# Reordering a pipelined two-layer graph kernel: GpSimd order, a shorter cosine, earlier slots and VB, one exponential

## The edit

On GpSimd, YW0 (`zero_rows`) and XB (`biased_input`) come ahead of the one-hot marks, and the cutoff ends the step. The cosine polynomial has degree five in place of six in the squared distance, with other coefficients, and its dependent phases go from ten to seven: the factor `live` (one or zero) enters through `base` in the middle, and the last drain is gone. On VectorE `slots` and `slot_values` run ahead of the third P and of `compare`. On ScalarE the exponential E is one instruction over all four banks, VB is copied ahead of the second softplus, and the gaussians come ahead of the second bias copy. On TensorE the third scatter and the zero rows come ahead of ow2 and of the output product.

```diff
--- before.py
+++ after.py
@@ -61,6 +61,8 @@
 MAGIC = 1.5 * 2.0 ** 23
 
 COS = [(-1.0) ** k * (math.pi / 10) ** (2 * k) / math.factorial(2 * k) for k in range(7)]
+NEAR = [0.9999999997791541, -0.04934802136928899, 0.00040587091547618164,
+        -1.3352119493761967e-06, 2.349370685284555e-09, -2.439593198759758e-12]
 
 GRAPH_OF = [0, 0, 0, 0, 0, 0, 1, 1, 1, 1, 1, 1]
 
@@ -132,6 +134,7 @@
         lines = sb("lines", [N, 3, SLOTS])
         acc = sb("acc", [N, SLOTS])
         live = sb("live", [N, SLOTS])
+        base = sb("base", [N, SLOTS])
 
 
         YT = sb("YT", [N, YS, 2 * G, C + TAB])
@@ -381,22 +384,20 @@
                 nc.gpsimd.drain()
                 nc.gpsimd.tensor_tensor(usq2[:], usq[:], usq[:], ALU.mult)
                 for k in range(3):
-                    nc.gpsimd.tensor_scalar(lines[:, k, :], usq[:], COS[2 * k + 1], COS[2 * k], ALU.mult, ALU.add)
+                    nc.gpsimd.tensor_scalar(lines[:, k, :], usq[:], NEAR[2 * k + 1], NEAR[2 * k], ALU.mult, ALU.add)
                 nc.gpsimd.drain()
-                nc.gpsimd.tensor_scalar(acc[:], usq2[:], COS[6], None, ALU.mult)
+                nc.gpsimd.tensor_tensor(acc[:], lines[:, 2, :], usq2[:], ALU.mult)
+                nc.gpsimd.tensor_tensor(base[:], lines[:, 0, :], live[:], ALU.mult)
                 nc.gpsimd.drain()
-                for k in (2, 1, 0):
-                    nc.gpsimd.tensor_tensor(acc[:], acc[:], lines[:, k, :], ALU.add)
-                    nc.gpsimd.drain()
-                    if k:
-                        nc.gpsimd.tensor_tensor(acc[:], acc[:], usq2[:], ALU.mult)
-                        nc.gpsimd.drain()
-                nc.gpsimd.tensor_tensor(acc[:], acc[:], acc[:], ALU.mult)
+                nc.gpsimd.tensor_tensor(acc[:], acc[:], lines[:, 1, :], ALU.add)
+                nc.gpsimd.drain()
+                nc.gpsimd.tensor_tensor(acc[:], acc[:], usq2[:], ALU.mult)
+                nc.gpsimd.drain()
+                nc.gpsimd.tensor_tensor(acc[:], acc[:], base[:], ALU.add)
                 nc.gpsimd.drain()
                 for g in range(2):
                     after(pool, oh_ready[g], n - RING)
-                nc.gpsimd.tensor_tensor(RC[:, n % RING, :], acc[:], live[:], ALU.mult).then_inc(s["rc_ready"], 1)
-                nc.gpsimd.drain()
+                nc.gpsimd.tensor_tensor(RC[:, n % RING, :], acc[:], acc[:], ALU.mult).then_inc(s["rc_ready"], 1)
 
             def output(n):
                 pool.wait_ge(s["shift_ready"], n + 2)
@@ -410,14 +411,15 @@
             def step(u):
                 if on(u - 5):
                     residual(u - 5)
+                if on(u):
+                    zero_rows(u)
+                if on(u - 2):
+                    biased_input(u - 2)
                 if on(u - 1):
                     marks(u - 1)
-                if on(u - 2):
-                    biased_input(u - 2)
                 if on(u - 5):
                     output(u - 5)
                 if on(u):
-                    zero_rows(u)
                     cutoff(u)
 
             steps(step)
@@ -494,8 +496,7 @@
 
             def hidden_exp(n):
                 after(act, s["h_mm"], n)
-                nc.scalar.activation(E[:, 0:2, :], HH[:, 0:2, :], ACT.Exp, bias=FB1)
-                nc.scalar.activation(E[:, 2:PER, :], HH[:, 2:PER, :], ACT.Exp, bias=FB1).then_inc(s["e_ready"], 1)
+                nc.scalar.activation(E[:], HH, ACT.Exp, bias=FB1).then_inc(s["e_ready"], 1)
 
             def hidden_soft(n):
                 after(act, s["e_ready"], n)
@@ -569,18 +570,19 @@
                     hidden_soft(u - 1)
                 if on(n1):
                     act_norm(act, s, norms + 1, 0, Z, X1[:, n1 % RING, :], s["x1_ready"])
+                if on(u):
+                    repeat_values(u)
                 if on(u - 3) and not late:
                     soft_exp(u - 3)
                     soft_log(u - 3)
-                if on(u):
-                    repeat_values(u)
                 if on(u) or on(n1):
                     aggregate_and_keys(u)
                 if on(u - 1):
                     bias_bank(u - 1, 0)
-                    bias_bank(u - 1, 1)
                 if on(u):
                     gaussians(u)
+                if on(u - 1):
+                    bias_bank(u - 1, 1)
 
             steps(step)
 
@@ -868,19 +870,18 @@
                     v_shift(v, s, norms + 1, k0, k1)
                 if on(a1):
                     without_largest(a1)
+                if on(a):
+                    slots(a)
                 if u == -1:
                     w0_hidden()
                 if on(a1):
                     next_largest(a1)
+                if on(a):
+                    slot_values(a)
                 if on(b2):
                     times_y(b2, 2)
-                if on(a):
-                    slots(a)
                 if on(a1):
                     compare(a1)
-                if on(a):
-                    slot_values(a)
-                if on(a1):
                     count(a1)
                 if u == -1:
                     w0_columns()
@@ -1151,13 +1152,13 @@
                     pe_agg2(pe, s, n1, n1 % RING, n1 % LOADS)
                 if on(a):
                     spread(a)
+                if on(b2):
+                    scatter(b2, 2)
+                    zeros(b2, 1).then_inc(s["agg_mm"], 1)
                 if on(c1) and not late:
                     pe_ow2(pe, s, c1)
                 if on(n1):
                     pe_out(pe, s, n1, s["ka_ready"], u + 1, u % RING)
-                if on(b2):
-                    scatter(b2, 2)
-                    zeros(b2, 1).then_inc(s["agg_mm"], 1)
                 if u == 0:
                     keep_warm(4).then_inc(banks_written, 1)
                 if on(a1):
```

## What the kernel has to compute

```python
# layer 0: a filter for each edge from 20 gaussians of the distance
f_ij = jnp.exp(coeff * diff * diff)
rcut = 0.5 * (jnp.cos(d_ij * (math.pi / CUTOFF)) + 1.0) * (d_ij < CUTOFF)
y = x @ w_in2f
W = (ssp(f_ij @ fw1 + fb1) @ fw2 + fb2) * rcut[..., None]   # ssp = softplus - log 2
agg = jnp.einsum('bjf,bijf->bif', y, W)
out = ssp(agg @ ow1 + ob1) @ ow2 + ob2
x = layernorm(x + out)
# layer 1: rows of adj divided by their sums
agg = jnp.einsum('bnm,bmf->bnf', adj / adj.sum(-1, keepdims=True), x)
out = leaky_relu(agg @ W.T + b)
x = layernorm(x + out)
```

## Where the time went without the edit

| | |
|---|---|
| median of 3 runs | 420.57 us (420.0 to 421.56) |
| profiled execution | 420.42 us, span 418.6 us |
| TensorE matmul busy | 359.9 us (86%) |
| VectorE busy | 368.7 us (88%) |
| ScalarE busy | 330.3 us (79%) |
| GpSimd busy | 309.4 us (74%) |
| idle of TensorE ahead of the transposes of VB (L1101) | 31.5 us, ended by VB (L531) |
| idle of VectorE ahead of P (L739) | 18.9 us, ended by Wb (L990) |
| idle of ScalarE ahead of the bias copies (L476) | 21.1 us, ended by P (L739) |
| mean DMA rate | 53 GB/s |

### Profiler output for the unedited kernel

One profiled execution on the slowest core, in us unless ns is written; L12 is line 12 of the kernel. 1 busy time (PEld: TensorE's weight loads), 2 busy tenths in 40 slices (PEclk: granted clock), 3 DMA queues, 4 the chain that ended last, 5 costly groups with the idle time before them and its releaser, 6 DMA issues. The chain is left out here.

```text
span 418.6 us, 11060 instructions
## 1 busy us (share of the span) xinstructions
PE 359.9 (86%) x3020; PEld 326.6 (78%) x3020; DVE 368.7 (88%) x1682; ACT 330.3 (79%) x715; POOL 309.4 (74%) x742
## 2 busy tenths in 40 slices
PE   4679999899999999999999999999999998999732
PEld 2468888888888888888898888888898888888621
DVE  6777899999999999999999999999999999987532
ACT  3477888888888888888888888988888888887330
POOL 0686777888888888888888888888888878886221
PEclk9969999999999999999999999999999999999965
DMA  6101112112211222112211222122212211100000
GB/s 183 51 27 52 52 52 64 50 55 63 66 42 51 63 65 63 42 63 65 63 36 56 66 63 65 39 64 65 63 29 63 66 38 40 40 27 27 14 13 27
DMA packets 23535, 22.31 MB, mean 53 GB/s; under 512 B 2608, under 2 KB 23344, under 8 KB 23472
## 3 DMA queue, kind: packets, MB, share of 16 engines
q1 hardware_dynamic: 23472, 21.58, 17.3%
HBM read 17.38 MB, written 4.19 MB: 52 GB/s over the span
## 5 line engine op out<-in xcount | busy, mean ns | idle before, releaser
L990 PEld LDWEIGHTS Wb<-packed,S 128*128 128x128 f32 x768 | 94.1, 193 | 16.9 <-issue 16.9
L990 PE MATMUL AG<-OH,P 128*128 128x128 f32 x768 | 106.7, 275 | 0.0
L331 POOL TENSOR_SCALAR OH<-KEY,SV,RC 128x128 f32<-128x128 f32 x128 | 106.0, 839 | 0.9 <-POOL RC L398 0.9
L990 PE MATMUL Wb<-packed,S 128*128 128x128 f32 x768 | 105.3, 281 | 0.0
L990 PEld LDWEIGHTS AG<-OH,P 128*128 128x128 f32 x768 | 96.4, 192 | 0.1
L739 DVE TENSOR_TENSOR P<-Wb,YT 128x512 f32<-128x512 f32 x96 | 65.2, 679 | 18.9 <-PE Wb L990 18.9
L476 ACT COPY Wb<-rows 128x512 f32<-128x512 f32 x96 | 54.4, 591 | 21.1 <-DVE P L739 21.1
L331 DVE TENSOR_SCALAR OH<-KEY,SV,RC 128x128 f32<-128x128 f32 x192 | 57.2, 351 | 0.0
L502 ACT ACTIVATE S<-E 128x1536 f32<-128x1536 f32 x32 | 47.6, 1487 | 0.0
L1101 PE MATMUL M<-ident,VB 128*128 128x128 f32 x96 | 17.3, 291 | 31.5 <-ACT VB L531 31.5
L1101 PEld LDWEIGHTS M<-ident,VB 128*128 128x128 f32 x96 | 10.3, 145 | 36.9 <-issue 36.9
(11 more groups left out here) (133 smaller groups left out, 918.6 us busy)
## 6 DMA issues: line engine op xcount, KB each, us to landing
ADJ<-in_adjT SPq DMA_DIRECT2D x32, 128.0 KB, 2.1
XT<-in_xT SPq DMA_DIRECT2D x32, 128.0 KB, 2.1
X<-in_x SPq DMA_DIRECT2D x32, 128.0 KB, 2.1
ADN<-in_adj SPq DMA_DIRECT2D x32, 128.0 KB, 2.2
result<-OUT SPq DMA_DIRECT2D x32, 128.0 KB, 2.1
packed<-in_weights SPq DMA_DIRECT2D x1, 256.0 KB, 2.8
rows<-in_biases SPq DMA_DIRECT2D x1, 192.0 KB, 3.8
packed<-in_weights SPq DMA_DIRECT2D x1, 140.0 KB, 2.6
```

The source lines that it names most:

```text
L331: return eng.tensor_scalar(into, keys, value, w, ALU.is_equal, ALU.mult)
L990: return nc.tensor.matmul(o, w, m, start=start, stop=stop, skip_group_check=skip)
```

## A guess before measuring

A loop through VectorE, ScalarE and TensorE set 11.80 us a pair; once opened, VectorE would limit at 11.2 us. Saving 0.6 us over about 30 pairs gives 18 us, so 402.5 us, range 395 to 413.

## Measured

Run time went down by 6.8%.

The changed kernel takes 392.18 us (391.94 to 394.35, 4 runs), beside 421.06 us for the kernel before on the same chip: ratio 0.932, 95% interval 0.928 to 0.937. The change saves 28.9 us.

The account below looks back on a forecast made before the run.

Parts of the forecast that it names:

- The loop and its opening: VectorE through SV, ScalarE's VB, TensorE's transposes to the next P set 11.80 us a pair; SV comes about 1.6 us earlier.
- The wait of TensorE: TensorE idles 1.0 us a pair for VB; with VB copied ahead of soft_exp this should almost go.
- No more than 1.0 us a pair can be had: TensorE is busy 10.78 us of the 11.80 us pair, which caps the gain at 1.0 us.
- the limit behind the loop: VectorE, its busy time plus wait nearly the whole 11.80 us, is the next limit, at about 11.1 us a pair.
- 0.4 us of waiting: VectorE's idle time for Wb in each pair, counted as saved.
- 0.3 us of collisions: On VectorE, YW no longer stretches `first`; 0.3 of 0.6 us a pair counted, since moved GpSimd instructions meet others.
- margin for imperfect meshing: Allowance on the VectorE pair, raising it from about 11.1 to 11.2 us.
- GpSimd doesn't bind: GpSimd, busy 9.71 us a pair, loses three cutoff phases, about 1 us, and is no limit.
- The way to a slower time that the forecast named: Moved GpSimd instructions stretch VectorE's SV copies, M0 and KEY by 0.6 us more a pair: about 427 us.

## Review

### Why the time fell by 28.9 us, and where the prediction fell short

**The main cause.** A loop set the pace of the kernel before, not a full engine: VectorE up to the slot values SV, ScalarE's copy VB, TensorE's transposes and its run up to the next filters, for which VectorE waited. Earlier slots and an earlier VB opened it. Two runs show it from both sides. With only these two orders changed, the kernel before fell from 420.7 to 408.95 us; with only these two undone, the changed kernel rose from 392.2 to 418.5 us, where TensorE again waits 0.76 us a pair for VB and VectorE 0.74 us ahead of Z, which comes behind the product ow2. Without them all the rest gains 0.6%; by themselves they gain 11.8 us, and the full 28.9 us need the limits behind the loop lifted too. Which of the two, VectorE's order or the place of VB, does more wasn't tried apart. The trace of the kernel before says that they belong together: ScalarE waits only 0.29 us for SV ahead of VB there, having just done the second softplus, so in that pair earlier slots alone could start VB at most 0.29 us sooner (an estimate from this wait). TensorE's wait for VB was 1.03 us a pair.

**The other pieces matter only behind it.** Once the loop is open, three limits lie close together: GpSimd with the old cosine at 11.3 to 11.4 us a pair, TensorE's wait for the second softplus with the old TensorE order at 11.2, and TensorE's own work at 10.8. In the changed kernel, the old ten-phase cosine put back alone costs 13.5 us (405.66). The old TensorE order put back alone costs 8.9 us (401.05). The old GpSimd order put back alone costs nothing: 389.55 us. The gaussians ahead of the second bias copy were not run alone, and their share is open. Nor was the single exponential; it lasts 1.54 us, where the two halves took 1.69 us from the start of the first to the end of the second.

**Point by point:**

- The loop and its opening: right. SV was forecast 1.6 us earlier against P of group 0, and it is (5.6 us after it, before 7.2). That it fits so closely is partly luck: in that stretch the copy into SV became 0.20 us shorter, but M, mask and shift 0.37 us longer, none of it in the forecast's sum. The wait of TensorE was forecast to almost go, and it is gone. "No more than 1.0 us a pair can be had" was right too: a pair went from 11.79 to 10.78 us.
- The step that failed is the limit behind the loop and its size. The forecast took VectorE as the next limit, with a pair of 11.1 us (0.4 us of waiting and 0.3 us of collisions saved), and 11.2 us with a margin for imperfect meshing: 0.6 us a pair over 30 pairs, 18 us. In the run the next limit is TensorE, busy 279.8 of 280 us, at 10.78 us a pair. That is 1.01 us a pair over 26 pairs, 26.3 us, and 1.9 us in the ends of the pipeline. The term that was mis-sized is VectorE's busy time: it fell from 11.24 to 10.67 us in one pair, 0.57 us where 0.3 was counted. Its idle time fell from 0.56 to 0.16 us, the 0.4 us that were counted, and the margin of 0.1 us was not needed.
- The 0.3 us were credited to a part that isn't needed. The forecast gave them to the new order of GpSimd, since YW stretched `first`. In the kernel before, that order alone made `first` 0.44 us shorter and KEY 0.43 us longer, and the time 422.0 us. In the changed kernel either side clears `first`, which took 802 ns before: with the old VectorE and VB orders it takes 178 ns, and with the old GpSimd order 232 ns, while the kernel then takes 389.55 us.
- "GpSimd doesn't bind" was right for the changed kernel, yet only thanks to the three phases taken out, which the forecast priced at about 1 us (1.2 by the starts in the trace) but gave no worth. It read GpSimd's 9.71 us busy in a pair; with the gaps of its drains and small instructions GpSimd in fact fills 11.3 to 11.4 us with the old cosine.
- The TensorE order was left out of the forecast. The VB copy ahead of the second softplus makes S2 later; the third scatter ahead of ow2 covers that. With the old order there, TensorE waits 0.3 us a pair for the second softplus, and 8.9 us are lost.
- The way to a slower time that the forecast named, VectorE stretched by moved GpSimd instructions, happened in small. (Its 427 us for 0.6 us more a pair fits only if the 0.4 us of waiting are still saved; 0.6 us in each of 30 pairs are 18 us by themselves.) From 100 to 300 us of the changed kernel, these grew from 285, 172 and 150 ns:

```profile
L761 DVE TENSOR_SCALAR M<-ADJ 128x256 f32<-128x256 f32 x19 | 7.1, 373 | 0.0
L812 DVE TENSOR_TENSOR mask<-YT,place 128x22 f32<-128x22 f32 x19 | 6.5, 344 | 0.0
L637 DVE SCALAR_TENSOR_TENSOR shift<-mv,rstd 128x4 f32<-128x4 f32 x19 | 5.0, 265 | 0.0
```

They add up to 0.37 us a pair, less than `first`, `over` (the other product of compare) and the SV copies gave back (0.62, 0.19 and 0.20 us).

### What to carry to other kernels

When no engine is full, follow the waits round: an engine that waits for a second, which waits for the first, is a loop, and moving the link work (here SV and VB) ahead of work that nobody waits for can be worth the whole idle time, down to the next limit: here 11.8 us by itself, and 28.9 us with the limits behind it lifted too. So rank those limits, each with its gaps and not by busy time alone, because a piece that is worth little while the loop is closed can be much of the gain once it is open: all the other pieces together gained 0.6% then, and afterwards the cosine was worth 13.5 us and the TensorE order 8.9 us. A copy moved ahead on one engine makes its neighbour late; look for who waits for that, and reorder there too.

### What the runs showed of the hardware

A collision between VectorE and GpSimd can make a small instruction last several times as long. In the kernel before, `first` (two inputs in SBUF) ended at 208.24 and YW at 208.19, and took 0.80 us, where the product of its shape took 0.18. With the new GpSimd order alone, KEY (two inputs in SBUF) took 834 ns beside XB instead of 407. It isn't always VectorE that pays: in the kernel before, KEY took its 407 ns beside GpSimd's one-hot marks, and the mark that starts at 203.3, when KEY and M0 run, took 1035 ns where the others took 792 to 809. P of 128x512, with one input in PSUM, took 0.67 us beside XB (206.06, XB from 205.88 to 206.61), and 0.69 and 0.67 us in its other two places of that pair. The Trainium skill, SBUF — State Buffer, section "Who interferes with whom", says that the port pair which the two engines share is an exclusive lock, and that a VectorE instruction with two SBUF inputs contends with a GpSimd instruction that reads SBUF; the rows of `first` and KEY agree.

Not expected was how much of GpSimd's time its busy time leaves out. In the pair with the ten-phase cosine, RC starts at 205.37 and takes 0.21 us, and Z starts at 205.82, though nothing of another engine is waited for: a 0.21 us instruction with its drain costs 0.45 us there. The Trainium skill, Perfetto Trace Analysis, section "GPSIMD Engine Instruction", advises to time GpSimd instructions by the spacing of their starts and not by their spans. In this pair that matters: the spacing is 0.45 us, the drain between them included, and the span 0.21 us.
